# The experts' blocks of a four-part network: a product issued ahead of the output product, and ternary pieces made from magnitude, sign and one comparison

## The edit

In TensorE's program the product of head 6 + r moves from behind the output product of block r-2 to ahead of it. In the ternary pieces ScalarE makes the magnitude and the sign of a piece in two new instructions at the end of its round. VectorE compares the magnitude with one bound in place of comparing the piece with an upper and a lower bound. GpSimd multiplies the result by the sign in place of subtracting the two comparisons, and then by the scale as before. GpSimd also makes one table of bounds in place of two, once.

```diff
@@ TensorE @@
                     hidden(r)
-                    output(r - 2)
                     if AHEAD + r < following.heads:
                         product(AHEAD + r)
+                    output(r - 2)
@@ ScalarE @@
+                def sign_piece(t):
+                    act.wait_ge(rounded_made, t // 2 + 1)
+                    if t >= 2:
+                        act.wait_ge(ternary_made, t - 1)
+                    piece = ternary[:, t * PIECE:(t + 1) * PIECE]
+                    act.activation(outside[:, t % 2].rearrange("p g n -> p (g n)"), piece, ACT.Abs).then_inc(size_made, 1)
+                    act.activation(signs[:, t % 2], piece, ACT.Sign).then_inc(signs_made, 1)
...
                     if 0 <= r - 10 < ROUNDS:
                         round_piece(r - 10)
+                    for t in piece_at(r, 20):
+                        sign_piece(t)
@@ VectorE, compare_piece @@
                     if t == 0:
-                        dve.wait_ge(bound_made, 2)
-                    elif t >= 2:
-                        dve.wait_ge(ternary_made, t - 1)
-                    dve.tensor_tensor(above[:, t % 2], piece, bound[:, 0, groups, None].to_broadcast(full),
-                                      ALU.is_gt).then_inc(above_made, 1)
-                    dve.tensor_tensor(below[:, t % 2], piece, bound[:, 1, groups, None].to_broadcast(full),
-                                      ALU.is_lt).then_inc(below_made, 1)
+                        dve.wait_ge(bound_made, 1)
+                    dve.wait_ge(size_made, t + 1)
+                    dve.tensor_tensor(outside[:, t % 2], outside[:, t % 2], bound[:, groups, None].to_broadcast(full),
+                                      ALU.is_gt).then_inc(outside_made, 1)
@@ GpSimd, scales and ternary_piece @@
-                    for k, side in enumerate((1.0, -1.0)):
-                        pool.tensor_scalar(bound[:, k], scale[:], side * (0.5 + 2.0 ** -9), None,
-                                           ALU.mult).then_inc(bound_made, 1)
+                    pool.tensor_scalar(bound[:], scale[:], 0.5 + 2.0 ** -9, None, ALU.mult).then_inc(bound_made, 1)
...
-                    pool.wait_ge(below_made, t + 1)
-                    pool.wait_ge(above_made, t + 1)
-                    pool.tensor_tensor(above[:, t % 2], above[:, t % 2], below[:, t % 2], ALU.subtract).then_inc(sign_made, 1)
-                    pool.wait_ge(sign_made, t + 1)
+                    pool.wait_ge(outside_made, t + 1)
+                    pool.wait_ge(signs_made, t + 1)
+                    pool.tensor_tensor(outside[:, t % 2], outside[:, t % 2],
+                                       signs[:, t % 2].rearrange("p (g n) -> p g n", n=ROWGROUP),
+                                       ALU.mult).then_inc(signed_made, 1)
+                    pool.wait_ge(signed_made, t + 1)
                     pool.tensor_tensor(ternary[:, t * PIECE:(t + 1) * PIECE].rearrange("p (g n) -> p g n", n=ROWGROUP),
-                                       above[:, t % 2], scale[:, t * NG:(t + 1) * NG, None].to_broadcast(full),
+                                       outside[:, t % 2], scale[:, t * NG:(t + 1) * NG, None].to_broadcast(full),
                                        ALU.mult).then_inc(ternary_made, 1)
```

More of the change, by code:

```diff
@@ L845, in experts @@
         scale = sb("scale", [P, TILES * NG], BF16)
[L846 to L850, removed]
+        bound = sb("bound", [P, TILES * NG])
+        outside = sb("outside", [P, 2, NG, ROWGROUP])
+        signs = sb("signs", [P, 2, PIECE])
+        (ternary_in, halved_made, rounded_made, sums_made, scale_raw_made, scale_made, bound_made, size_made, outside_made,
+         signs_made, signed_made, ternary_made) = (sem(n) for n in (
             "ternary_in", "halved_made", "rounded_made", "sums_made", "scale_raw_made", "scale_made", "bound_made",
-            "above_made", "below_made", "sign_made", "ternary_made"))
+            "size_made", "outside_made", "signs_made", "signed_made", "ternary_made"))
         x_in_s = [sem(f"x_in_s{g}") for g in range(GROUPS)]
@@ L1377, in compare_piece @@
                     groups = slice(t * NG, (t + 1) * NG)
-                    piece = ternary[:, t * PIECE:(t + 1) * PIECE].rearrange("p (g n) -> p g n", n=ROWGROUP)
                     if t == 0:
-                        dve.wait_ge(bound_made, 2)
-                    elif t >= 2:
-                        dve.wait_ge(ternary_made, t - 1)
-                    dve.tensor_tensor(above[:, t % 2], piece, bound[:, 0, groups, None].to_broadcast(full),
-                                      ALU.is_gt).then_inc(above_made, 1)
-                    dve.tensor_tensor(below[:, t % 2], piece, bound[:, 1, groups, None].to_broadcast(full),
-                                      ALU.is_lt).then_inc(below_made, 1)
+                        dve.wait_ge(bound_made, 1)
+                    dve.wait_ge(size_made, t + 1)
+                    dve.tensor_tensor(outside[:, t % 2], outside[:, t % 2], bound[:, groups, None].to_broadcast(full),
+                                      ALU.is_gt).then_inc(outside_made, 1)
                 block_low(0)
```

## The computation

```python
# experts, w1 (8, 352, 256), w2 (8, 256, 176)
gate_up = einsum('th,eoh->eto', x, w1);  g, u = split(gate_up, 2)
expert_out = einsum('eti,ehi->eth', silu(g) * u, w2)
out = einsum('eth,te->th', expert_out, combine)        # top 2 of 8
...
# wide attention: v = ctx @ Wv ; out = (attn @ v) @ Wo
...
def _ternary_weight(w, group_size):                    # W_fc (1024, 256), W_proj (256, 1024), groups of 64
    wb = w.astype(bfloat16);  wg = wb.reshape(-1, group_size)
    scale = clip(mean(abs(wg), axis=-1, keepdims=True), 1e-08, None)
    q = clip(round(wg / scale), -1.0, 1.0)
    return (q * scale).reshape(w.shape)
```

## Where the time went without the edit

| | before |
|---|---|
| time, median of 3 executions | 937.55 us (931.9 to 938.18) |
| time of the profiled execution | 938.55 us |
| its span | 936.8 us |
| mean granted TensorE clock | 0.927 |
| PE busy | 802.9 us (86%) |
| DVE busy | 665.7 us (71%) |
| POOL busy | 530.4 us (57%) |
| ACT busy | 515.8 us (55%) |

### Its profile

The page is one execution under the profiler, slowest core; times in us unless marked ns, Lnnn a source line. Parts: engine busy times, 40 slices in busy tenths (PEclk is TensorE's granted clock), DMA queues, the critical chain, the costliest instruction groups (busy, mean ns, idle before and its releaser), DMA issues. The chain is left out here.

```text
span 936.8 us, 20819 instructions
## 1 busy us (share of the span) xinstructions
PE 802.9 (86%) x6004; PEld 667.6 (71%) x6004; DVE 665.7 (71%) x1597; ACT 515.8 (55%) x1156; POOL 530.4 (57%) x763
## 2 busy tenths in 40 slices
PE   1689899874768999469999999999999999859997
PEld 1557677654747788347888888888888888747886
DVE  4478888845754689347878788777887887526884
ACT  2457767634546854235655655655655555416664
POOL 6478898833036779255556556556555554205663
PEclk9879999975559999779999999999999999979999
DMA  3711110008602333220111101111111110001221
GB/s 107 190 39 53 48 39 33 25 18 290 255 29 77 98 104 97 67 65 21 38 44 43 42 28 36 36 36 42 36 42 42 36 34 19 7 18 62 73 71 52
DMA packets 59294, 58.46 MB, mean 62 GB/s; under 512 B 14458, under 2 KB 55806, under 8 KB 58466
## 3 DMA queue, kind: packets, MB, share of 16 engines
q1 hardware_dynamic: 55826, 48.42, 16.3%
q0 software_dynamic: 3408, 9.31, 3.7%
HBM read 42.11 MB, written 15.60 MB: 62 GB/s over the span
## 5 line engine op out<-in xcount | busy, mean ns | idle before, releaser
L1946 POOL TENSOR_TENSOR w_rnorm<-w_ssq,minus_half 128x4 f32<-128x4 f32 x128 | 129.2, 1020 | 16.3 <-DVE w_ssq L1847 14.7
L1939 POOL TENSOR_TENSOR w_pn<-w_probs,w_rsums 128x256 f32<-128x256 f32 x64 | 39.2, 613 | 170.2 <-DVE w_rsums L1855 170.2
L1766 PE MATMUL w_o_ps<-w_weights,e_weights 128*128 128x256 f32 x768 | 109.0, 292 | 1.4 <-DVE e_weights L1871 1.4
L1717 PE MATMUL w_q_ps<-w_weights,w_xnt 128*128 128x512 f32 x384 | 103.1, 404 | 0.1
L1847 DVE TENSOR_REDUCE w_ssq<-w_squares 128x4 f32<-128x516 f32 x128 | 87.6, 689 | 18.4 <-ACT w_squares L1794 14.3
L1766 PEld LDWEIGHTS w_o_ps<-w_weights,e_weights 128*128 128x128 f32 x768 | 97.5, 194 | 1.7 <-DVE e_weights L1871 1.7
L1815 ACT CAST e_weights<-w_y_ps 128x512 fp32r<-128x512 f32 x64 | 37.7, 589 | 89.9 <-PE w_y_ps L1755 89.7
L1717 PEld LDWEIGHTS w_q_ps<-w_weights,w_xnt 128*128 128x128 f32 x384 | 72.1, 191 | 21.0 <-DVE w_qn L1863 4.1
L1871 DVE TENSOR_TENSOR e_weights<-w_y_ps,e_weights 128x512 fp32r<-128x512 f32 x64 | 44.2, 690 | 38.2 <-ACT e_weights L1815 37.6
L666 POOL TENSOR_TENSOR n_kb<-n_kt,n_mask 128x512 f32<-128x512 f32 x64 | 64.8, 1043 | 4.9 <-ACT n_kt L512 4.9
L1710 PE MATMUL w_k_ps<-w_weights,w_cts 128*128 128x512 f32 x192 | 62.3, 433 | 4.8 <-DVE w_kn L1863 3.7
(11 more groups left out here) (265 smaller groups left out, 2131.8 us busy)
## 6 DMA issues: line engine op xcount, KB each, us to landing
rows_scratch<-e_yb SPq DMA_DIRECT2D x39, 128.0 KB, 1.8
n_xt<-in_x_dram SPq DMA_DIRECT2D x16, 128.0 KB, 2.3
n_xres<-in_x_dram SPq DMA_DIRECT2D x16, 128.0 KB, 2.1
x_scratch<-n_xres SPq DMA_DIRECT2D x16, 128.0 KB, 1.7
w_weights_raw<-in_w_wo_dram SPq DMA_DIRECT2D x1, 2048.0 KB, 14.1
w_weights_raw<-in_w_wq_dram SPq DMA_DIRECT2D x1, 2048.0 KB, 13.6
normed_scratch<-ternary SPq DMA_DIRECT2D x4, 512.0 KB, 13.0
w_xt<-x_scratch SPq DMA_DIRECT2D x16, 128.0 KB, 2.1
```

What stands on the lines that cost most here:

```text
L1717: mm = pe.matmul(q_ps[:], xnt[:, a, k, :], wq[:, b, k, cols], start=(a + b + k == 0), stop=(b == 1 and k == DK - 1))
L1766: mm = pe.matmul(o_ps[:, 0:DIM], y[:, a, h, :], w.product(b, q * QUAD + h), start=(q + h + a + b == 0), stop=(q == NQ - 1 and h == QUAD - ...
L1946: pool.tensor_tensor(rnorm[:, i, :], ssq[:, i, :], minus_half[:].to_broadcast([P, QUAD]), ALU.pow).then_inc(rnorm_made, 1)
```

## Forecast, written ahead of the run

The prediction took TensorE's wait plus product to cost rounds 2 to 9, and VectorE to bound the ternary-piece rounds. It summed 3.5 + 0.8 = 4.3 us off 937.55, giving 933.2 us, between 926.5 and 939.0 us.

## Timing with the edit

The kernel now needs 0.56% less time.

| | before | after |
|---|---|---|
| median of 20 executions each | 938.22 us (931.9 to 942.14) | 932.89 us (929.01 to 936.4) |
| ratio, 95% interval | | 0.9944, 0.9929 to 0.9958 |
| profiled execution, its span | 938.55 us, 936.8 us | 932.02 us, 930.2 us |
| mean granted TensorE clock | 0.927 | 0.932 |
| PE / DVE busy | 802.9 / 665.7 us | 796.8 / 655.0 us |

What follows compares the result with a forecast made beforehand.

Steps and rivals of the forecast that it cites:

- the first term: Rounds 2 to 9, head's product moved ahead of the output product: 0.44 us off each of 8 rounds, 3.5 us.
- That takes 0.44 us off each of 8 rounds: 3.5 us.: Rounds 2 to 9: the head's product, 0.44 us, runs inside TensorE's 0.56 us wait before the output product.
- should not be the thing that holds the next hidden rows: Rounds with a product: moved ahead, it comes to ScalarE and VectorE earlier, so should not delay hidden rows; no size given.
- The second comparison is worth 0.8 us: Ternary-piece rounds: dropping VectorE's second comparison, about 0.75 us, gains 0.05 us a round over 16 rounds, 0 to 2.5 us possible.
- TensorE ... allows perhaps 2.5 to 2.6 us a round.: Ternary-piece rounds, 2.67 us each: TensorE, 19 us busy in 20, limits how far they can shorten.
- keeps two operations a piece: Ternary pieces: GpSimd's operation count stays at two a piece; no time was given for it.
- VectorE bounds the round: Ternary-piece rounds: VectorE shows no idle before the comparisons, so it sets the 2.67 us round.
- found room: ScalarE in the ternary-piece rounds: has room for two more instructions of some 0.37 us.
- No table was loaded for the sign: Strongest feared slowdown: Sign outside the tanh's table, two loads of 1.283 us in each of 16 rounds, 41 us, about 974 us.

## Review

### Why the time came out as predicted, and where two steps missed

The main cause of the measured gain is that moving the head's product ahead of the output product cut a chain that ran through three engines (TensorE, ScalarE and VectorE) and set the length of eight rounds. Before, the product ran behind the output product on TensorE; ScalarE then made its high part, VectorE its low part, and only behind that, because VectorE works in order, came the activation and the low part of the hidden rows for which the next output product waited. The chain in the trace before:

```profile
291.79 0.60 PE L961 MATMUL e_prod_ps<-w_weights_raw 128*128 128x256 f32 x2
...
292.42 0.37 ACT L1083 CAST w_weights<-e_prod_ps 128x256 fp32r<-128x256 f32 x1 [1.18 <-PE e_prod_ps L961]
...
292.83 0.42 DVE L1233 TENSOR_TENSOR w_weights<-e_prod_ps,w_weights 128x256 fp32r<-128x256 f32 x1 [1.68 <-ACT w_weights L1083]
...
293.17 0.33 DVE L1355 SCALAR_TENSOR_TENSOR e_silu<-e_silu,e_wide_ps 128x176 f32<-128x176 f32 x1
...
293.53 0.34 DVE L1360 TENSOR_TENSOR e_h<-e_wide_ps,e_silu 128x176 f32<-128x176 f32 x1
...
293.79 0.41 DVE L1366 TENSOR_TENSOR e_ht<-e_r_ps,e_ht 88x256 fp32r<-88x256 f32 x1
```

L961 is the product, L1083 and L1233 its high and its low part, L1355 and L1360 the activation and L1366 the low part of the hidden rows. The output product follows at 294.35 us and the next product at 295.17 us, 3.38 us behind the first. Over the eight rounds this loop took 3.37 us a round. With the product moved alone the kernel took 934.11 us, ratio 0.9948, and those eight rounds 22.2 us in place of 27.0. With the product left where it was and only VectorE's low part of it made a round later, the kernel took 934.37 us, ratio 0.9943, and the rounds 21.5 us: cutting the chain at another place gives as much.

- **The total.** 933.2 us was predicted, 932.89 measured; 4.3 us of gain were predicted and 5.3 measured (3.9 to 6.7), so the forecast of a small gain holds. That the two times lie 0.3 us apart is partly luck: the first term came out 1.6 us too small, and the time before was 938.22 us over 20 executions where the sum started from 937.55 us. The range of 926.5 to 939.0 us held the time before as well, so the total alone says nothing of the mechanism.
- **"That takes 0.44 us off each of 8 rounds: 3.5 us."** This term was mis-sized: it measured 0.64 us a round, 5.1 us. The prediction counted the product's own time, hidden in a wait of 0.56 us, as if the wait stayed. Between the starts of the hidden product and of the output product TensorE took 1.77 us before (292.58 to 294.35 us in its trace) and 1.34 us after with the head's product in it (289.87 to 291.21 us): the wait went as well. That is 0.43 us more, and with the 0.44 us of the product 0.87. About 0.2 us of it are given back, mainly in a gap of 0.29 us before the next hidden product in every other round, which the profile puts down to TensorE's own issue; rounds now alternate between 2.56 and about 2.9 us.
- **The product "should not be the thing that holds the next hidden rows".** Right, and shown by the kernel with only VectorE's order changed: its wait before the output product sums to 0.8 us from 276 to 314 us, against 5.0 us before. But it was said as an aside, and the sum did not price it.
- **The second comparison is worth 0.8 us.** In the trace the rounds that make ternary pieces (20 to 37) became 0.5 us shorter in all, with the ternary change alone 0.7 us; in time that change alone cannot be measured (ratio 1.0007, 0.9987 to 1.0028). The prediction gave two reasons for so small a gain, VectorE's wait for the magnitude behind the tanh and TensorE's own work. The wait is there, 11.5 us over the 16 pieces; the other reason is the next step.
- **"TensorE ... allows perhaps 2.5 to 2.6 us a round."** The size was near, as the rounds took 2.56 us, but TensorE was not the cause, and this step failed. TensorE's 19 us busy in 20 did not bound the rounds: with GpSimd's multiplication by the sign left out and the magnitude made ahead of the tanh the same rounds took 2.36 us. The second hold was GpSimd. The prediction said that it keeps two operations a piece and did not add them up: gather, two multiplications and the gaps are 2.60 us from start to start. In the kernel before, the gather, a subtraction and a multiplication were the whole round already, 2.69 us here and 2.67 or 2.68 us in the rounds beside it, and the profile shows no idle time on GpSimd over 0.15 us:

```profile
351.18 0.99 POOL L1448 DMA_INDIRECT e_xb<-normed_scratch,e_source  x1 [0.15 <-PE e_l_ps L1011]
...
353.87 0.99 POOL L1448 DMA_INDIRECT e_xb<-normed_scratch,e_source  x1 [0.15 <-PE e_l_ps L1011]
```

So the prediction's reading that VectorE bounds the round was half of it: GpSimd had as little room, and with VectorE relieved the round could fall no further than to GpSimd's 2.60 us. With the magnitude ahead of the tanh and all of GpSimd's work kept, the first rounds took about 2.37 us and the last 2.74 us, 43.4 us in all and no gain in time over the changed kernel (ratio 0.9949 to before, against 0.9944).

- **ScalarE.** The two new instructions took 0.41 us each, not 0.37, and found room. No table was loaded for the sign: from 270 to 400 us the one load of 1283 ns is the one that was there before. The Trainium skill, ScalarE: Activation LUTs, section Table sets, says that cheap functions, abs among them, are in every set as filler; for abs beside tanh this trace agrees.

### What to carry to other kernels

A wait before an instruction is not just a hole to fill: follow back what ends it, through the in-order program of each engine, and see whether the moved work stands in that chain. If it does, the move can take the wait away as well as fill it, and reordering one engine that is nowhere near busy (VectorE, 9.75 us busy in the 20 us from 280 us on) can give the same. And before pricing work taken off the engine without idle time, add up one round of every other engine from start to start, waits on each other included; busy shares of 96% on TensorE and 91% on GpSimd, beside VectorE's 98%, did not say which of the two was the next bound.

### What the runs showed of the hardware

VectorE's comparison of 128x256 f32 with both inputs in SBUF takes 0.41 to 0.45 us when GpSimd's multiplications or subtractions do not overlap it and up to 1.01 us when they do. In one pair GpSimd bore it instead: in the kernel before a comparison that started at 342.12 us took 0.41 us, and GpSimd's multiplication, started 0.05 us behind it, took 0.83 us where 0.61 us is its time alone. In the kernel before, the first pair of comparisons and a later one, GpSimd's subtraction under way in the latter:

```profile
335.17 0.41 DVE L1383 TENSOR_TENSOR e_above<-ternary,e_bound 128x256 f32<-128x256 f32 x1
335.50 0.42 DVE L1385 TENSOR_TENSOR e_below<-ternary,e_bound 128x256 f32<-128x256 f32 x1
```

```profile
352.19 0.75 POOL L1465 TENSOR_TENSOR e_above<-e_above,e_below 128x256 f32<-128x256 f32 x1
...
352.52 0.72 DVE L1383 TENSOR_TENSOR e_above<-ternary,e_bound 128x256 f32<-128x256 f32 x1
...
353.02 0.69 POOL L1467 TENSOR_TENSOR ternary<-e_above,e_scale 128x256 f32<-128x256 f32 x1
...
353.16 0.83 DVE L1385 TENSOR_TENSOR e_below<-ternary,e_bound 128x256 f32<-128x256 f32 x1
```

With the magnitude ahead of the tanh the two overlapped more, and both grew: the comparison to between 0.79 and 1.01 us in most of the later rounds, GpSimd's multiplication from 0.75 to 0.96 us. With the multiplication by the sign left out every comparison took 0.41 to 0.43 us. VectorE's subtractions with one input in PSUM stayed at 0.41 to 0.43 us in all of these kernels. The Trainium skill, GPSIMD Engine Reference, section Specifications, says that GpSimd shares its SBUF interfaces with VectorE, with contention for VectorE's instructions that have two SBUF inputs; these rows agree. So about 0.7 of the 1.55 us that the two comparisons took a round goes with GpSimd's overlap (an estimate: 0.72 + 0.83 us less 0.41 + 0.42 us), and the one comparison left takes up to 0.70 us for the same reason.
